# Expert tiles of the last wave ordered by unit, in a fused block on one Trainium2 core

### What is the reference?

```python
x = x + 0.5 * quantized_ffn(layernorm(x))        # int8 product, per-row scale
x = x + gated_recurrence_and_mlp(layernorm(x))   # conv, rg-lru scan, gelu MLP
x = x + 0.5 * quantized_ffn(layernorm(x))
x = x + 0.5 * moe(layernorm(x))                  # pass 0
x = x + gated_linear_attention(layernorm(x))     # 16 sequences of 256
x = x + 0.5 * moe(layernorm(x))                  # pass 1

def moe(x):                                      # 8 routed experts, top 2, one shared
    scores, idx = top_k(sigmoid(x @ Wr.T + rb), 2)
    cw = (one_hot(idx, 8) * scores[..., None]).sum(-2)
    out = expert(x, shared)
    for e in range(8):
        out = out + cw[..., e:e+1] * expert(x, e)   # silu(x@Wg.T) * (x@Wu.T) @ Wd.T
    return out
```

### What does the change do?

In the last wave the table holds three runs of tiles: rows of units 0 to 5, of unit 6, of unit 7 (in the wave before it two runs). A unit counts as whole after a number of tiles that holds for any routing: 57 for units 0 to 5, 64 for unit 6, 71 for unit 7. `rows_done` holds the rows of a unit together, so that a unit is one transfer (two for late units of pass 1). From tile 57 of pass 0 on, the tiles use other PSUM banks. The loads at the start are one per unit, the constants are issued from ScalarE's queue, and part of the preparation moves from VectorE to ScalarE. The counts of the routing take 5 products instead of 14. The step lists of all engines are reordered.

```diff
+WAVE_PARTS = (1, 1, 1, 2, 3)
+def units_whole(tiles):
+    last = WAVE_START[WAVES - 1]
+    if tiles >= NT:
+        return UNITS
+    if tiles >= -(-(TOP_K * (UNITS - 1) * GROUP + E_ROUTED * (P - 1)) // P):
+        return UNITS - 1
+    return UNITS - 2 if tiles >= last + E_ROUTED else 0
+UNIT_DONE = [next(t for t in range(NT + 1) if units_whole(t) > u) for u in range(UNITS)]
...
         def r_counts_tensor(pe, u, p):
             pe.wait_ge(s_first2, n(u, p))
-            for t in range(TILES + 1):
-                dst = bank[R_BANK][:, t * E_ROUTED:(t + 1) * E_ROUTED]
-                for v in range(t):
-                    m = pe.matmul(dst, ones_bf[:, :], chosen[u % 2][:, v, :], start=(v == 0), stop=(v == t - 1 and t == TILES))
-                if t < TILES:
-                    pe.matmul(dst, before_bf[:, :], chosen[u % 2][:, t, :], start=(t == 0), stop=True)
+            every = bank[R_BANK][:, 0:(TILES + 1) * E_ROUTED]
+            pe.matmul(every, before_bf[:, :], chosen[u % 2][:, :, :], start=True, stop=False)
+            for t in range(TILES):
+                later = TILES - t
+                m = pe.matmul(every[:, (t + 1) * E_ROUTED:], ones_bf[:, :],
+                              chosen[u % 2][:, t, None, :].to_broadcast([P, later, E_ROUTED]),
+                              start=False, stop=(t == TILES - 1))
...
+        SWITCH = UNIT_DONE[0]
-        UP_BANKS = [[0 if j < WAVE_START[1] else (0, 3, 4)[j % 3] for j in range(NT)],
+        UP_BANKS = [[0 if j < WAVE_START[1] else (0, 3, 4)[j % 3] if j < SWITCH else (4, 5)[j % 2] for j in range(NT)],
...
-        IO_BANKS = [[(1, 2)[s % 2] for s in range(STEPS)],
+        IO_BANKS = [[(1, 2)[s % 2] if s < SWITCH else (6, 7)[s % 2] for s in range(STEPS)],
...
-        def t_stored_sync(sp_, p):
+        def t_stored_sync(sp_, p, u):
             for k in range(RING):
-                sp_.wait_ge(s_st[k], 16 * len(range(k, NT * (p + 1), RING)))
+                sp_.wait_ge(s_st[k], 16 * len(range(k, NT * p + UNIT_DONE[u], RING)))
...
         def c_fetch_sync(sp_, u, p):
             if p == 0 and u >= 4:
                 sp_.wait_ge(s_add, n(u, p) - 4)
-            for r in range(TOP_K):
-                src = rows_done[(r * UNITS + u) * GROUP:(r * UNITS + u + 1) * GROUP, :].rearrange("(t p) d -> p t d", p=P)
-                sp_.dma_start(tiled(c_place(u, p, r)), src).then_inc(s_got[u], 16)
+            src = rows_done[TOP_K * u * GROUP:TOP_K * (u + 1) * GROUP, :].rearrange(
+                "(p r t) d -> p r (t d)", p=P, r=TOP_K)
+            if p and u >= 4:
+                for r in range(TOP_K):
+                    sp_.dma_start(c_place(u, p, r), src[:, r, :]).then_inc(s_unit[u], 16)
+            else:
+                sp_.dma_start(got[u % 4], src).then_inc(s_unit[u], 16)
...
         def g_turn_tensor(pe, u):
             if u == 0:
-                pe.wait_ge(s_thid, NT)
-                pe.wait_ge(s_tyc, NT)
+                pe.wait_ge(s_thid, SWITCH)
+                pe.wait_ge(s_ttc, SWITCH)
+                pe.wait_ge(s_tyc, SWITCH - LAG_DOWN)
...
+        def k_loads_scalar(act):
+            act.dma_start(cols[:, :], cols_in).then_inc(s_first, 16)
+            act.dma_start(consts[:, :], consts_in).then_inc(s_first, 16)
+            act.dma_start(rows[:, :], rows_in).then_inc(s_first, 16)
+            act.dma_start(wq_int, wq64.bitcast(I32).rearrange("p (n w) -> p n w", w=2)).then_inc(s_first, 16)
+            act.wait_ge(s_first, 16 * FIRST)
...
         def k_loads_sync(sp_):
-            sp_.dma_start(x[:, 0, :, :], x_in[:, 0, :, :]).then_inc(s_first, 16)
...
-            for i in range(1, PAIRS):
-                sp_.dma_start(x[:, i, :, :], x_in[:, i, :, :]).then_inc(s_xin.get(i, s_load), 16)
+            for u in range(UNITS):
+                sp_.dma_start(xu(u), x_in[:, u // 2, u % 2, :]).then_inc(s_unit[u], 16)
```

The queue of loads (SyncE) at the end of pass 1, as an example of the new order:

```diff
+            t_weights_sync(sp_, 1, 64)
+            t_stored_sync(sp_, 1, 0)
+            c_fetch_sync(sp_, 0, 1)
+            t_weights_sync(sp_, 1, 65)
+            t_load_sync(sp_, 1, 67)
+            t_weights_sync(sp_, 1, 66)
+            t_load_sync(sp_, 1, 68)
+            c_fetch_sync(sp_, 1, 1)
...
             t_weights_sync(sp_, 1, 70)
-            t_stored_sync(sp_, 1)
-            c_fetch_sync(sp_, 0, 1)
...
+            t_stored_sync(sp_, 1, 6)
+            o_store_sync(sp_, 3)
             c_fetch_sync(sp_, 6, 1)
-            o_store_sync(sp_, 0)
+            t_stored_sync(sp_, 1, 7)
             c_fetch_sync(sp_, 7, 1)
```

More of the change, by code:

```diff
@@ L163, in macaron_kernel @@
         ehid = two("ehid", [P, IJ, GROUP])
[L165 to L172, removed]
+        cnt = sb("cnt", [P, MOST_PARTS, E_ROUTED])
+        tl = sb("tl", [P, MOST_PARTS, E_ROUTED])
+        bound = sb("bound", [P, MOST_PARTS + 1, E_ROUTED])
+        base = sb("base", [P, MOST_PARTS * E_ROUTED + 1])
+        avail = sb("avail", [P, MOST_PARTS, E_ROUTED])
+        cum = sb("cum", [P, MOST_PARTS, E_ROUTED])
+        step = sb("step", [P, MOST_PARTS, E_ROUTED])
+        skip = sb("skip", [P, MOST_PARTS * E_ROUTED])
+        over = sb("over", [P, MOST_PARTS * E_ROUTED])
         unused = sb("unused", [P, LAST_WAVE])
-        cmp = sb("cmp", [P, WIDEST, E_ROUTED])
-        cmpt = sb("cmpt", [P, WIDEST, E_ROUTED])
+        cmp_early = sb("cmp_early", [P, WIDEST * E_ROUTED])
+        cmpt_early = sb("cmpt_early", [P, WIDEST * E_ROUTED])
+        late_cmp = hid[1][:, :, :].rearrange("p j c -> p (j c)")
         etabf = sb("etabf", [P, LAST_WAVE])
-        stab = sb("stab", [P, WIDEST])
+        stab = sb("stab", [P, max(b - a for a, b in zip(WAVE_START, WAVE_START[1:]))])
         rtabf = sb("rtabf", [P, LAST_WAVE])
@@ L676, in r_turn_tensor @@
             pe.wait_ge(s_rxn, n(u, p))
+            if p and u == 0:
+                pe.wait_ge(s_tyc, NT)
             if n(u, p) > 1:
@@ L770, in r_scatter_gpsimd, with compared @@
                     ap=sidx[h][:, k:k + 1], axis=0), in_=xx[h][:, r, t, :], in_offset=None).then_inc(s_scat[h], 16)
+        def compared(w):
+            wide, segs = WAVE_START[w + 1] - WAVE_START[w], WAVE_PARTS[w] * E_ROUTED
+            if w == WAVES - 1:
+                places = late_cmp[:, 0:wide * segs], late_cmp[:, wide * segs:2 * wide * segs]
+            else:
+                places = cmp_early[:, 0:wide * segs], cmpt_early[:, 0:wide * segs]
+            return [a.rearrange("p (j s) -> p j s", s=segs) for a in places]
@@ L773, in table_vector, with run, over_s @@
+        def run(a, parts):
+            return a[:, 0:parts, :].rearrange("p k e -> p (k e)")
+        taken = bound[:, 0, :]
         def table_vector(dve, p, w):
             lo, hi = WAVE_START[w], WAVE_START[w + 1]
[L775 to L779, removed]
+            wide, parts, last = hi - lo, WAVE_PARTS[w], w == WAVES - 1
+            segs = parts * E_ROUTED
+            cmp, cmpt = compared(w)
+            def over_s(a):
+                return a[:, None, :].to_broadcast([P, wide, segs])
@@ L790, in table_vector @@
[L790 to L800, removed]
+            dve_step(dve, dve.tensor_scalar(tl[:, 0:parts, :], cnt[:, 0:parts, :], 1.0 / P, half if last else -half, ALU.mult, ALU.add))
@@ new lines, in table_vector @@
+            dve_step(dve, dve.tensor_scalar(tl[:, 0:parts, :], tl[:, 0:parts, :], MAGIC, None, ALU.add))
+            dve_step(dve, dve.tensor_scalar(bound[:, 1:parts + 1, :], tl[:, 0:parts, :], -MAGIC, float(P), ALU.add, ALU.mult))
+            if last:
+                dve_step(dve, dve.tensor_tensor(bound[:, 1, :], bound[:, 1, :], taken, ALU.max))
+            dve.tensor_tensor(base[:, 0:segs].rearrange("p (k e) -> p k e", k=parts), bound[:, 0:parts, :],
+                              region[:, None, :].to_broadcast([P, parts, E_ROUTED]), ALU.add)
@@ new lines, in table_vector @@
+            dve_step(dve, dve.tensor_tensor(avail[:, 0:parts, :], bound[:, 1:parts + 1, :], bound[:, 0:parts, :], ALU.subtract))
+            dve.tensor_tensor_scan(run(cum, parts), run(ones24, parts), run(avail, parts), 0.0, ALU.mult, ALU.add)
+            dve_step(dve, dve.tensor_tensor(skip[:, 0:segs], base[:, 1:segs + 1], base[:, 0:segs], ALU.subtract))
+            dve_step(dve, dve.tensor_tensor(skip[:, 0:segs], skip[:, 0:segs], run(avail, parts), ALU.subtract))
+            dve_step(dve, dve.tensor_tensor(cmp, consts[:, K_J128:K_J128 + wide, None].to_broadcast([P, wide, segs]),
+                                            over_s(run(cum, parts)), ALU.is_ge))
@@ new lines, in table_vector @@
+            if parts == 1:
+                dve.tensor_reduce(etab[p][:, lo:hi], cmp, AX.X, ALU.add)
+            else:
+                dve_step(dve, dve.tensor_tensor(cmpt, cmp, over_s(over[:, (MOST_PARTS - parts) * E_ROUTED:]), ALU.mult))
+                dve_step(dve, dve.tensor_reduce(etab[p][:, lo:hi], cmpt, AX.X, ALU.add))
+            dve_step(dve, dve.tensor_tensor(cmpt, cmp, over_s(skip[:, 0:segs]), ALU.mult))
```

(249 more changed lines are left out.)

1977 lines of the change are left out of this document (937 added, 1040 removed).

### What does the profiler show before the change?

The page is one execution under the profiler, slowest core; times in us unless marked ns, Lnnn a source line. Parts: engine busy times, 40 slices in busy tenths (PEclk is TensorE's granted clock), DMA queues, the critical chain, the costliest instruction groups (busy, mean ns, idle before and its releaser), DMA issues.

```text
span 768.7 us, 14615 instructions
## 1 busy us (share of the span) xinstructions
PE 644.4 (84%) x4312; PEld 506.5 (66%) x4312; DVE 495.3 (64%) x1704; ACT 384.4 (50%) x969; POOL 385.4 (50%) x401
## 2 busy tenths in 40 slices
PE   0396999999899998887985889899899989978951
PEld 0243655656567877777973577778788987768841
DVE  4968678679797666354324697978945965533316
ACT  1255788887676644453441606454466235434520
POOL 2335344418658477677442304264654754674540
PEclk9796999999999999999998699999999999999985
DMA  9993000000043446757675300015254244367839
GB/s 332 410 412 151 0 2 1 0 1 29 18 115 91 140 136 177 196 156 211 191 211 145 99 1 1 15 44 139 76 151 124 86 145 119 109 176 205 235 104 297
DMA packets 73565, 100.98 MB, mean 131 GB/s; under 512 B 10416, under 2 KB 45104, under 8 KB 73232
## 3 DMA queue, kind: packets, MB, share of 16 engines
q1 hardware_dynamic: 64848, 82.21, 36.3%
q0 software_dynamic: 8640, 17.84, 6.4%
HBM read 61.79 MB, written 38.23 MB: 130 GB/s over the span
## 4 chain that ended last, share of the span: by engine, by line
PE 47%; DVE 14%; issue 11%; POOL 10%; DMA 9%; ACT 6%; SPq 3%; POOLq 0%; DVEq 0%; ACTq 0%
PE bank L971 10%; PE bank L952 5%; POOL rows_by_expert L769 4%; PE bank L464 4%; DMA tin<-rows_by_expert 4%; PE bank L290 3%; PE bank L1171 3%; PE bank L615 3%; POOL rows_done L1021 2%; PE bank L295 2%; PE bank L629 2%; PE bank L644 2%; PE bank L841 2%; ACT tt L335 2%; PE bank L866 2%
## 5 line engine op out<-in xcount | busy, mean ns | idle before, releaser
L769 POOL DMA_INDIRECT rows_by_expert<-xx,sidx x128 | 126.2, 986 | 79.3 <-issue 36.5
L971 PE MATMUL bank<-tint,twt 128*128 128x128 f32 x1136 | 153.2, 279 | 5.1 <-DVE thidt L1010 3.8
L971 PEld LDWEIGHTS bank<-tint,twt 128*128 128x128 f32 x1136 | 140.0, 194 | 7.5 <-DVE thidt L1010 5.4
L1010 DVE TENSOR_TENSOR thidt<-tsil,bank 128x256 f32<-128x256 f32 x142 | 58.9, 420 | 118.2 <-ACT tsil L989 91.2
L1021 POOL DMA_INDIRECT rows_done<-tout,tin x98 | 96.6, 986 | 75.4 <-ACT tout L994 54.3
L952 PE MATMUL bank<-e_dn,thidt 128*128 x568 | 91.2, 285 | 13.4 <-issue 9.7
L952 PEld LDWEIGHTS bank<-e_dn,thidt 128*128 128x128 f32 x568 | 77.5, 194 | 36.3 <-issue 36.0
L989 ACT ACTIVATE tsil<-bank 128x256 f32<-128x256 f32 x142 | 54.5, 384 | 83.3 <-PE bank L971 82.9
L982 ACT ACTIVATE tint<-bank 128x128 f32<-128x128 f32 x142 | 39.1, 277 | 92.0 <-PE bank L958 92.0
L1171 PE MATMUL bank<-bufA,bufB 128*128 128x128 f32 x448 | 59.8, 280 | 7.1 <-DVE at L1198 6.1
L1171 PEld LDWEIGHTS bank<-bufA,bufB 128*128 128x128 f32 x448 | 54.2, 192 | 14.3 <-DVE tseg L1193 7.8
(11 more groups left out here) (252 smaller groups left out, 1355.2 us busy)
## 6 DMA issues: line engine op xcount, KB each, us to landing
twt<-moe_gu SPq DMA_DIRECT2D x142, 256.0 KB
rows_by_expert<-tout SPq DMA_DIRECT2D x25, 715.0 KB, 20.2
tin<-rows_by_expert SPq DMA_DIRECT2D x142, 65.0 KB, 2.5
hid<-rows_done SPq DMA_DIRECT2D x24, 256.0 KB, 4.9
x<-x_in SPq DMA_DIRECT2D x4, 512.0 KB, 6.9
rows_by_expert<-xx,sidx POOLq DMA_INDIRECT x128
out<-x SPq DMA_DIRECT2D x8, 256.0 KB, 4.8
rows_done<-tout,tin POOLq DMA_INDIRECT x98, 2.8
```

Of the source, the lines that this page charges most:

```text
L769: pool.indirect_dma_start(out=rows_by_expert, out_offset=bass.IndirectOffsetOnAxis(ap=sidx[h][:, k:k + 1], axis=0), in_=xx[h][:, r, t, :], ...
L971: m = pe.matmul(bank[UP_BANKS[p][j]][:, c * P:(c + 1) * P], weights[:, c * P:(c + 1) * P], tint[g % TURNS][:, :], start=True, stop=True)
L1010: dve.tensor_tensor(thidt[g % TURNS][:, :, :].rearrange("p j c -> p (j c)"), tsil[g % TURNS][:, :], bank[UP_BANKS[p][j]][:, INNER:2 * INNE ...
```

### What were the times without the change?

| what | value |
|---|---|
| median of 3 runs | 768.39 us |
| profiled execution | 770.73 us, span 768.7 us |
| TensorE busy | 644.4 us (84%) |
| VectorE busy | 495.3 us (64%) |
| ScalarE busy | 384.4 us (50%) |
| GpSimd busy | 385.4 us (50%) |
| mean DMA rate | 131 GB/s |
| mean granted TensorE clock | 0.949 |

### What did the forecast say?

Two joints and both program ends were taken as bound by waiting, not an engine. Middle overlap 16, clock 2, end 10, start 4 and counts 2 summed to 34 us, giving 734 us, 720 to 751 in 8 of 10 cases.

### Faster or slower?

Run time went down by 4.1%.

The changed kernel takes 735.26 us (median of 10 runs, 734.29 to 738.59) against 767.71 us (10 runs, 764.48 to 770.09): a ratio of 0.9591 with a 95% interval of 0.957 to 0.9613, 32.5 us faster.

A forecast was written before the change was run, and what follows sets the result against it.

The forecast's parts named there:

- The gap of the middle joint: Between pass 0's last tile leaving ScalarE (403.36 us) and TensorE starting gated linear attention (430.12 us): a 27 us gap.
- The overlap of the middle: Pass 0 to attention: 14 tiles run beside fetch, sums and first attention; 16 us counted, some work only changing places.
- the clock: Middle of the kernel, granted clock 0.50 while TensorE idles: the clock staying up gives perhaps 2 us more.
- The picture of 14 tiles laid into the gap: Middle joint: 14 tiles at 0.89 + 0.45 us or more on TensorE, about 19 us, fit into 27 us.
- The end: After pass 1's last tile: seven of eight fetches and most adds and output stores move ahead; 10 us counted.
- the load queue: Loads now wait for stored tiles ahead of weight loads; 3 us taken back from the gain at the program's end.
- the 15 us of the forecast: After the last tile: one store, one fetch, two adds and one output store remain, roughly 15 us in place of 28.
- The start: Program start: loads by unit and constants on ScalarE's queue shorten the 5.71 us wait and relieve VectorE; 4 us.
- The counts: Routing counts: five products in place of fourteen, sixteen times over, give 2 us where TensorE is full.
- The wider tables lie mostly off the path: Tables on VectorE: widening costs a few operations, mostly off the path; no term in the sum.

### Why was the prediction right, and where its terms were not?

The forecast was 734 us and the kernel takes 735.26 us. The main cause is what was forecast: the last 14 tiles of each pass now run while early units are already fetched and added. With the middle joint alone put back the kernel took 761.38 us (26.1 us lost), with the end alone 747.57 us (12.3 us lost), and with both put back 771.65 us, which is slower than the 768.01 us of the kernel before in those runs. Taking the overlap out of the changed kernel thus costs more than the whole gain, by 3.6 us. The exact hit is partly luck: the joints were sized too small and the rest too large.

- **The gap of the middle joint was misread, 27 us for 21.** The forecast took the last tile's output to be the one at 403.36 us in the chain of waits. That one was the sixth tile from the end; the chain goes through it because the stores queue on GpSimd behind it. The last two outputs run from 408.44 to 409.25 us, as one merged row, and the gap to the attention was 20.9 us. At the end the same reading was off by less: the last output ended at 741.33 us, 27.4 us before the end of the span, and not 28.
- **The overlap of the middle was put at 16 us, with 2 for the clock; it measured 26.1 us.** The picture of 14 tiles laid into the gap failed. The latency from tile 56 to the attention is still 20.7 us (381.75 to 402.44 us) and holds only four tiles. The other ten run between the attention's own steps. Against the kernel with this joint put back, the attention starts 22.2 us earlier and its fourth unit ends 18.2 us earlier with ten tiles already done in it; in that stretch TensorE is idle for 4.9 us and not 9.5. From tile 54 to the first tile of pass 1 the traces differ by 22.2 us (135.8 against 158.0), and 3.5 more are lost between that tile and the 29th of pass 1; that stretch was not taken apart.
- **The clock moved the right way.** Its granted share was 0.70 in the 20.9 us before the attention and 0.84 in the corresponding 21.2 us after, with TensorE busy for 8.98 and 10.52 us; the two levels are 1.2 and 2.4 GHz. What this alone is worth was not measured.
- **The end was put at 10 us net, 3 of them taken back for the load queue; it measured 12.3 us net.** The tail after the last tile fell from 24.9 us with the end put back to 12.1 us, near the 15 us of the forecast, and the last 15 tiles took 3.0 us longer (27.24 against 24.28 us). The 3 us were about right; their reason, a queue of loads held up by waits for stored tiles, was not shown. With the tile loads issued ahead of the first fetch the kernel took 738.63 us, no gain. The fetches themselves may be what slows the loads: the DMA engines are 89% busy from 688 us to the last tile, against 64% in the like stretch before (708 us on).
- **The start was put at 4 us; about 1 us came from the loads.** The first convolution began at 37.96 us after 39.07 us. The wait of 5.71 us for the first loads did not get shorter: VectorE now begins with statistics of unit 0 at 4.37 us, which came early, but the next step of its list is the product that makes the int8 weights, and for that it idles 3.64 us until the last of the constants is there. Their load ended at 8.86 us, after 8.30 us before. Behind the start the lead grows: the first expert tile's output starts 6.4 us earlier (232.48 against 238.87 us). Which edit gives that was not tested.

```profile
4.37 0.87 DVE L318 BATCH_NORM_STATS2 lq_stats<-x 128x6 f32<-128x128 f32 x4 [4.37 <-DMA x<-x_in]
8.88 0.29 DVE L1331 SCALAR_TENSOR_TENSOR wq<-hid,rows 128x128 f32<-128x128 int32 x1 [3.64 <-DMA hid<-wq]
```

- **The counts were put at 2 us; this stays open.** With fourteen products back the kernel took 739.82 us, 3.8 us more by the ratios to the kernel before, whose intervals overlap. In its trace the stretch from the first to the 29th tile of pass 1 took 115.3 us, against 111.8 to 113.3 us in four traces with five products. A gain of 2 to 4 us is likely and not shown.
- **"The wider tables lie mostly off the path" was wrong.** The last table grew from 3.0 us to 5.8 us on VectorE, with the product that releases TensorE queued behind it. With narrow tables in pass 1, and the end put back in both kernels compared, the twelve tiles around the table took 40.55 us instead of 43.07 us and the kernel 745.99 us instead of 747.57 us, a difference within the noise. Only 1.0 of the 2.5 us is seen at an equal granted clock (41.51 against 40.55 us, at 1.00); the rest stands beside a clock of 0.96 against 1.00. The 7 us of lead that this stretch loses (37.24 to 44.22 us) are busy time of TensorE, 31.41 us before and 38.21 us after, and hardly idle time (5.8 and 6.0 us). With both joints put back the same 254 products took 35.45 us at a clock of 1.00. So, as an estimate, 2.8 us of the loss go with the clock, which is 0.92 here, and some 4 us with work moved into the stretch, among it 48 second-layer products of the shared expert instead of 32.

So the sum 16 + 2 + 10 + 4 + 2 = 34 us reads, as measured, 36.4 us for both joints together (26.1 and 12.3 us one at a time) and -3.6 us for all the rest. Why the rest is a loss is only partly settled: with both joints put back its trace leads by 6.0 us at the first tile of pass 0, and then takes 117.2 us for 112.1 us from the first to the 29th tile of pass 1 and 41.5 us for 37.2 us over the next twelve, the wide tables being some of the latter. A step order laid out for the overlap may not suit a kernel without it; that was argued and not tried.

The latency of a store is one part of the chain that did not get shorter: the last store of result rows took 2.22 us before and 2.38 us after. The Trainium skill, page "DMA: Bandwidth & Descriptors", section "Anatomy of one DMA — SWDGE (gpsimd) path", fits a transfer by about 2.0 us plus its bytes over 436 GB/s and lays most of the 2 us to the confirmation of the write; for 64 KB that would be an estimate of 2.15 us, and the trace agrees for these two. The store at the middle joint of the changed kernel, beside other transfers, took 3.72 us, which the fit does not give.

### What carries over to other kernels?

Where a stage must wait for all of the one before, ask which part of its input can be whole sooner, and order the work so that it is; the latency of the hand-over stays, but what is left of the old stage fills it and fills the idle time of the new stage as well. Size such a gap from the last output of the producing engine in its timeline, not from the first link of the chain of waits. An index computation of a few microseconds may not be free on an engine whose list also holds the step that feeds the bottleneck: look at what stands behind it in the list. Before a slower stretch is put down to a wait, compare its busy time, its idle time and its granted clock: here 7 us that looked like waiting for a table were mostly moved work and a lower clock.

### What was not expected of the hardware?

With both joints put back, 144 fewer matrix products and fewer fetch transfers gave, with the other edits that stayed, no gain in time at all (771.65 against 768.01 us). A VectorE operation over 128 x 528 elements took 0.70 us and one over 128 x 176 elements 0.34 us, so three times the elements cost twice the time, and five operations of the larger size in a row stand in the chain of waits between two product groups of TensorE. Behind the same wide table the granted clock fell to 0.50 in the changed kernel (657 to 660 us) and stayed at 1.00 with both joints put back.
